# Causal attention front: projections and V cut into pieces, with the score fills set between them

### What is the reference?

```python
x = x + _L0_attn_a_ref(_layernorm(x), wq, wk, wv, wo)   # 32 query heads, 8 key/value heads
x = x + _L0_ffn_ref(...)
x = x + _L0_attn_b_ref(...)                             # selective scan
x = x + _L0_ffn_ref(...)
x = x + _L1_attn_a_ref(_layernorm(x), wq, wk, wv, wo)   # 32 query heads, 1 key/value head
x = x + _L1_ffn_ref(...)
...
# a causal attention:
q = (x @ wq).reshape(b, s, NH, HD)      # HD = 16
k = (x @ wk).reshape(b, s, NKV, HD)
v = (x @ wv).reshape(b, s, NKV, HD)
scores = jnp.where(causal, jnp.einsum('bihd,bjhd->bhij', q, repeat(k)) * SCALE, -inf)
out = jnp.einsum('bhij,bjhd->bihd', jax.nn.softmax(scores, axis=-1), repeat(v))
return out.reshape(b, s, NH * HD) @ wo
```

### What was edited?

The projections become four pieces of one 128-feature product each ("pk" three times, then "proj"), and V becomes eight pieces of one token tile each ("vt"). Seven projections now come first, then three fills and one piece of V in turn until both batches of V are done (the eighth piece has one fill before it), then one fill, projection 7 and projection 8 with a fill after each of their first two products, the first nmt, and projection 9. The st steps and all that follows are as before, and so is the arithmetic. The waits of a projection stand before each of its pieces.

```diff
--- before.py
+++ after.py
@@ -215,10 +215,24 @@
                 if n >= NF and n % NF == NMT_BEHIND - 1:
                     ahead.append(("nmt", n // NF - 1))
             ahead += [None] * NMT_BEHIND + [("nmt", GROUPS - 1)]
-            steps = [("proj", i) for i in range(6)]
-            steps += ahead[:6] + [("proj", 6)] + ahead[6:14] + [("proj", 7)] + ahead[14:NF] + [("v", 0)]
+            def projected(*which):
+                return [x for i in which for x in [("pk", i, k) for k in range(KC - 1)] + [("proj", i)]]
+
             done = NF + NMT_BEHIND + 1
-            steps += ahead[NF:done] + [("proj", 8), ("v", 1), ("proj", 9)]
+            steps = projected(*range(7))
+            pieces = [("vt", n, t) for n in range(BATCH) for t in range(NTB)]
+            for n, piece in enumerate(pieces):
+                steps += ahead[3 * n:min(3 * n + 3, NF)] + [piece]
+                if piece[2] == NTB - 1:
+                    steps.append(("v", piece[1]))
+            early = ahead[NF:done - 1]
+            steps.append(early.pop(0))
+            for i in (7, 8):
+                for piece in projected(i):
+                    steps.append(piece)
+                    if piece[0] == "pk" and piece[2] < 2:
+                        steps.append(early.pop(0))
+            steps += [ahead[done - 1]] + projected(9)
             for u in range(UNITS):
                 want = min(len(ahead), NF + NMT_BEHIND + 1 + -(-(u + LEAD) * (NF + 1) // PER))
                 steps.append(("st", u))
@@ -301,10 +315,10 @@
             m, kv = am[s], KV[s]
             group = HEADS // kv
             for step in STEPS:
-                if step[0] == "proj":
-                    i = step[1]
+                if step[0] in ("pk", "proj"):
+                    i, k = step[1], step[2] if step[0] == "pk" else KC - 1
                     kind, mm, b = PROJ[i]
-                    a = ring_of(step)
+                    a = ring_of(("proj", i))
                     if kind == "k":
                         pe.wait_ge(m["wk"], DMA)
                     elif s == ATTN_A:
@@ -315,21 +329,21 @@
                     w = a_wk_sb[:, :, 0:kv * HD] if kind == "k" else a_wq_sb[:, :, mm * P:mm * P + P]
                     if a >= NA:
                         pe.wait_ge(m["ring"], a - NA + 1)
-                    for k in range(KC):
-                        last = nc.tensor.matmul(PS[0:w.shape[2], ABANKS[a % NA], :], w[:, k, :], XT[:, k, b * SEQ:b * SEQ + SEQ],
-                                                start=k == 0, stop=k == KC - 1)
-                    last.then_inc(m["fill"], 1)
-                    transposes(pe, s, BEHIND[s].get(i, ()))
-                elif step[0] == "v":
-                    n = step[1]
+                    last = nc.tensor.matmul(PS[0:w.shape[2], ABANKS[a % NA], :], w[:, k, :], XT[:, k, b * SEQ:b * SEQ + SEQ],
+                                            start=k == 0, stop=k == KC - 1)
+                    if step[0] == "proj":
+                        last.then_inc(m["fill"], 1)
+                        transposes(pe, s, BEHIND[s].get(i, ()))
+                elif step[0] == "vt":
+                    n, t = step[1:]
                     pe.wait_ge(m["wv"], DMA)
                     pe.wait_ge(xt_ready, NT * s + NTB * (n + 1))
-                    for t in range(NTB):
-                        for k in range(KC):
-                            last = nc.tensor.matmul(PS[:, OB if n == 0 else 5, t * kv * HD:(t + 1) * kv * HD],
-                                                    XT[:, k, (n * NTB + t) * P:(n * NTB + t + 1) * P], a_wv_sb[:, k, 0:kv * HD],
-                                                    start=k == 0, stop=k == KC - 1)
-                    last.then_inc(m["v_ps"], 1)
+                    for k in range(KC):
+                        last = nc.tensor.matmul(PS[:, OB if n == 0 else 5, t * kv * HD:(t + 1) * kv * HD],
+                                                XT[:, k, (n * NTB + t) * P:(n * NTB + t + 1) * P], a_wv_sb[:, k, 0:kv * HD],
+                                                start=k == 0, stop=k == KC - 1)
+                    if t == NTB - 1:
+                        last.then_inc(m["v_ps"], 1)
                 elif step[0] == "fill":
                     g, f = step[1:]
                     b, h0 = g * GH // HEADS, g * GH % HEADS
```

### What does the profiler show before the change?

One profiled execution on the slowest core, in us unless ns is written; L12 is line 12 of the kernel. 1 busy time (PEld: TensorE's weight loads), 2 busy tenths in 40 slices (PEclk: granted clock), 3 DMA queues, 4 the chain that ended last, 5 costly groups with the idle time before them and its releaser, 6 DMA issues.

```text
span 1568.7 us, 20799 instructions
## 1 busy us (share of the span) xinstructions
PE 1305.1 (83%) x8212; PEld 625.9 (40%) x8212; DVE 1004.4 (64%) x1289; ACT 520.7 (33%) x918; POOL 765.8 (49%) x826
## 2 busy tenths in 40 slices
PE   7899999995587879974877889789999988967558
PEld 3545535431232324421333335335455344435454
DVE  3477743577999996569999975444777344004843
ACT  2056543115444441045444421011664511111111
POOL 5344334202999995019999973142443353001203
PEclk9999999996798989967898999898999999977558
DMA  6560001115000000141000012045200020855001
GB/s 191 160 148 3 2 2 28 59 47 222 8 7 14 7 14 14 34 169 68 7 14 7 1 31 55 0 110 121 51 3 3 2 81 26 125 101 73 4 3 54
DMA packets 75232, 81.10 MB, mean 52 GB/s; under 512 B 12192, under 2 KB 62752, under 8 KB 72960
## 3 DMA queue, kind: packets, MB, share of 16 engines
q1 hardware_dynamic: 73600, 79.38, 20.0%
q0 software_dynamic: 1536, 0.40, 0.1%
HBM read 62.79 MB, written 16.58 MB: 51 GB/s over the span
## 4 chain that ended last, share of the span: by engine, by line
PE 49%; POOL 26%; DVE 13%; issue 6%; DMA 3%; ACT 3%; SPq 0%; DVEq 0%; ACTq 0%; POOLq 0%
POOL arena L1066 11%; POOL Wg L1066 5%; PE PS L319 5%; PE PS L395 5%; PE PS L351 4%; POOL arena L1038 4%; PE PS L382 4%; PE PS L919 4%; PE PS L898 3%; PE PS L751 3%; PE PS L1263 3%; PE PS L629 3%; DMA heads_qkv<-arena 2%; POOL Wg L1038 2%; PE PS L423 2%
## 5 line engine op out<-in xcount | busy, mean ns | idle before, releaser
L497 DVE TENSOR_REDUCE nmf<-PS 128x1 f32<-128x384 f32 (+3 forms) x352 | 203.6, 635 | 42.2 <-PE PS L353 42.1
L469 ACT ACTIVATE arena<-PS 128x1024 f32<-128x1024 f32 (+3 forms) x256 | 172.3, 707 | 146.2 <-PE PS L382 145.8
L949 PE MATMUL PS<-arena,ident 128*128 128x512 f32 x336 | 175.0, 658 | 49.0 <-POOL arena L1038 49.0
L1066 POOL TENSOR_TENSOR arena<-arena 128x1024 f32<-128x1024 f32 x84 | 195.7, 2351 | 2.2 <-DVE arena L1141 1.4
L587 POOL TENSOR_SCALAR_AFFINE_SELECT arena<-arena 128x256 f32<-128x256 f32 x256 | 103.0, 408 | 174.3 <-ACT arena L469 155.6
L1019 ACT ACTIVATE PS<-arena 128x511 f32<-128x511 f32 x256 | 165.7, 679 | 49.9 <-DVE arena L1152 30.0
L949 PE MATMUL PS<-Wg,ident 128*128 128x512 f32 x176 | 100.9, 716 | 75.0 <-DVE Wg L1156 39.9
L351 PE MATMUL PS<-arena 96*128 96x384 bf16 (+3 forms) x512 | 130.8, 305 | 9.9 <-DVE arena L488 5.2
L1152 DVE TENSOR_TENSOR_SCAN PS<-PS,arena 128x1024 f32<-128x1024 f32 x54 | 123.3, 2284 | 10.1 <-POOL arena L1066 9.2
L949 PEld LDWEIGHTS PS<-arena,ident 128*128 128x128 f32 x336 | 68.7, 211 | 148.0 <-issue 78.9
L898 PE MATMUL PS<-XT,arena 128*128 128x512 f32 x256 | 125.7, 607 | 0.0
(11 more groups left out here) (175 smaller groups left out, 2317.9 us busy)
## 6 DMA issues: line engine op xcount, KB each, us to landing
arena<-bc_dram SPq DMA_DIRECT2D x16, 1024.0 KB, 12.1
arena<-in_m_win SPq DMA_DIRECT2D x32, 256.0 KB, 2.7
split_q<-arena SPq DMA_DIRECT2D x48, 128.0 KB
arena<-split_q SPq DMA_DIRECT2D x16, 384.0 KB, 4.8
heads_qkv<-arena SPq DMA_DIRECT2D x24, 256.0 KB, 2.3
arena<-heads_qkv SPq DMA_DIRECT2D x12, 512.0 KB, 9.8
arena<-split_q SPq DMA_DIRECT2D x16, 256.0 KB, 5.6
X<-in_x SPq DMA_DIRECT2D x4, 512.0 KB, 5.7
```

The costliest lines, as they stand in the source:

```text
L469: nc.scalar.activation(PT[:, v % 2, 2 * pair:2 * pair + 2, 0:w], PS[:, 2 + u % 2 * 2:4 + u % 2 * 2, 0:w], ACT.Exp, scale=SCALE).then_inc(m ...
L497: nc.vector.tensor_reduce(nmf[:, g % 2, qt, h:h + n], PS[:, ABANKS[a % NA], 0:n * (qt + 1) * P].rearrange("p (h n) -> p h n", h=n), AX.X, ...
L949: last = nc.tensor.matmul(PS[:, 4 + k % 2, :], ident[:, :], chunk_buffer(q)[:, e, :], start=False, stop=c == NCH - 1 and e == 1)
L1066: nc.gpsimd.tensor_tensor(chunk_buffer(q), dtu[:, k % 2, :].unsqueeze(1).broadcast_to([P, 2, SEQ]), Bbc[:, 2 * c:2 * c + 2, :], ALU.mult). ...
```

### What were the times without the change?

| What | Value |
|---|---|
| Measured time, median of 3 runs | 1565.76 us (1564.05 to 1569.86) |
| Profiled execution | 1570.47 us, span 1568.7 us |
| PE / VectorE / ScalarE / GpSimd busy | 83% / 64% / 33% / 49% of the span |
| Chain that ended last | PE 49%, POOL 26%, DVE 13%, issue 6% |
| L319 (projections), PE | 160 records, 77.6 us, mean 636 ns |
| L329 (V), PE | 128 records, 18.0 us, mean 297 ns |
| L497 (row maxima of the fills), DVE | 352, 203.6 us, mean 635 ns |

### Did it help?

The kernel now needs 0.65% more time.

The changed kernel takes 1578.24 us (median of 22 runs, 1565.28 to 1583.51) against 1566.47 us for the kernel before, run beside it. The ratio is 1.0065, with a 95% interval of 1.0051 to 1.0079: slower, by 10 to 12 us, under 1% but clear of the noise. The profiled execution took 1579.79 us, span 1578.1 us.

The account below looks back on a forecast made before the run. The prediction blamed lost overlap, neither PE nor VectorE alone. The first attention's stretch falls from 40.6 to 36.5 us (38 with busy queues), the second's by 3 to 5: together 5 to 9, less a clock dip, giving 1560.0 us (1553.5 to 1565.5).

Parts of the forecast that it names:

- What is lost before is overlap: Stretch from sixth projection to first st step: neither PE (36.21 of 40.60 us) nor VectorE (17.98) alone explains its length.
- a dip: A clock dip after the fills was to take some of the 5 to 9 us gain; the stretch had 0.92.
- The 22 fills: Fills need 12.7 us of VectorE, at 0.58 each; both V's (7.1 us) go under that; 14 us estimated.
- New waits of about 2.4 us: At projections 7 and 8: projection 8's first product needs projection 7's bank drained, which fills standing first hid before.
- About 8 us from the end of projection 8 to the first st step: POOL splits projection 8 after its drains, then issues three DMAs (1.80 us), landing some 2 later: about 8 against 4.
- busy queues: First attention's stretch up to the first st step: 38 us with busy DMA queues, about 36.5 otherwise.
- The second attention has the same steps: Second attention: same steps without the memset and with cheaper V products, 3 to 5 us less.
- its way to slower: Thin fills and V pieces drop PE to 1.2 GHz, last three projections cost double: about 1570 us; slower chance 0.07.
- A sum of 5 to 9 us gained: Both attentions' gains together come to 5 to 9 us, of which a clock dip takes some.

### Why was the prediction wrong?

The kernel was forecast at 1560.0 us (1553.5 to 1565.5), with slower by over 0.5% at 0.07. It came out at 1578.24 us, 0.65% slower than before. The main cause is that two losses, of 14.0 and 10.2 us, outweigh what the new order saves, about 7 us in each of the two attentions' fronts up to the last projection:

1. **A wait for the row maxima, 8.06 us in the first attention and 5.90 us in the second.** The first score product that feeds an exponential (the first st step) needs them. Their transpose (nmt) now has one projection of 3.45 us between it and that product, where before it had two projections and a V. With the transpose moved ahead of the last three projections, both waits vanished and the kernel took 1557.89 us.
2. **A lower clock in the second attention's stretch of fills and V pieces, about 10 us.** There a V product has 16 columns, and the granted clock was 0.59 (1.00 in the first attention, where it has 128). With these products widened to 128 columns the clock was 1.00, the stretch 16.30 instead of 24.70 us, the front up to its last projection 56.8 instead of 67.0, and the kernel took 1568.32 us. Thin products do not bring the drop by themselves: with 16 columns and the transpose moved forward the profiled execution kept 1.00. What else it takes is open.

With both cures the kernel took 1549.28 us.

Step by step:

- *What is lost before is overlap.* Right in part. Some 3 us of the 7 gained in the first attention are the clock instead: in the front before, one projection took 5.37 us and one V 4.96, at a granted clock of 0.67 and 0.75, where another projection and the other V took 3.67 and 3.73 at 1.00. That the new order kept 1.00 there was luck, as the forecast counted on a dip; why it did is not shown.
- *The 22 fills (the short score products for the row maxima) and all of V take 14 us together.* Right for the first attention: 14.75 us (41.67 to 56.42), at full clock. The pieces themselves cost nothing: four projections cut in pieces took 13.90 us in a row.
- *New waits of about 2.4 us, as projection 8 needs the bank of projection 7 drained.* The number came out, in part by luck: that wait took 1.49 us, and another 0.88 us ahead of projection 7, for the reduce of a fill, had not been named.
- *About 8 us from the end of projection 8 to the first st step, with the maxima's DMAs landing some 2 us after their issue.* Here the first step failed. It was 12.08 us (68.04 to 80.12). GpSimd's part was sized well, about 4.1 us forecast to the start of the issue and 4.70 measured. The landing was mis-sized: 5.96 us instead of 2, and 5.38 in the second attention. The forecast allowed 1.5 us for busy queues (38 us instead of 36.5), but GpSimd's delay moves these DMAs to where the Q parts of projection 8 come back from DRAM: DMA share 0.89 in the wait. With GpSimd told to issue the maxima before its split of projection 8, the landing was 2.23 us in the first attention, at a share of 0.19. The Trainium skill ("DMA: Bandwidth & Descriptors", "Queues, rings and completion order") says that each DMA engine takes turns between the queues that have work, a packet at a time. The two landings agree with that, though no run here shows the turns themselves.
- *The second attention has the same steps, with cheaper V products, and gets 3 to 5 us shorter.* This step failed by more. Its front, up to the first st step, went from 64.19 to 72.93 us. Fewer columns did not make a V piece cheaper even at full clock (1.06 us for 16 columns, 1.11 for 128), and in the stretch with them PE fell, after two pieces at full clock, to the 1.2 GHz level (0.50 from 1057.6 to 1076.3), where a piece took 1.83 us. The forecast held such a drop as its way to slower, at 1570 us, with a chance of 0.07, low against what the trace before showed: the second front before had already run at 0.61 for the 8.80 us from its first V on, and the forecast read a clock in the first attention alone (0.92). The drop also came elsewhere than forecast, in the fills and V pieces and in half of projection 7, while the last two projections ran at full clock. The Trainium skill ("TensorE: Matmul & The Clock Gate", "What's actually happening") puts it so: "the default state is throttled, and activity releases the throttle". The traces here agree only in part: the clock went from 0.59 to 1.00 when the products were widened from 16 to 128 columns, but PE was busy for 23.29 of the 24.70 us at 0.59.
- *A sum of 5 to 9 us gained.* The gain up to the last projection was there in the first attention (7 us), and in the second once its V products were widened (56.8 us instead of 64.3 before). It was forecast net of a wait half as long, and with a clock that cost next to nothing.

### What carries over to other kernels?

Work that is moved off the path can have been the cover of something else: before V is taken from behind a transfer, add up that transfer's whole route (drain, the queue of the issuing engine, issue, landing amid what else is then in flight) and see what is left in front of the reader. If two calls share a list of steps, price each with its own shapes, and read the granted clock in each one's own window. Products with few columns are not cheap fillers: here 16 columns cost as much as 128 (1.06 and 1.11 us for a piece of V at full clock), and in a stretch with them the clock fell for the fills between them too.

### What did the runs show of the hardware that was not expected?

- The last of the same three 8 KB DMAs (those of the row maxima) landed 2.23 us after the issue at a DMA share of 0.19 and 5.96 us after it at 0.89; moving them 2.3 us earlier relative to the transpose in front of them was worth 6 us of wait.
- PE did more work in less time: eight times as many columns in the V products took 8.4 us off the stretch (24.70 to 16.30 us) and 10 us off the kernel.
- The lower clock did not come in every execution. With the transpose ahead of three projections and 16-column V products, the profiled execution kept 1.00 in the second front and took 1550.01 us, while five of the eight took 1557.77 to 1561.75 at a lower mean clock; with those products widened to 128 columns as well, all four runs lay within 1547.98 to 1551.46 us.
- The wait of 8.06 us had a second price: the granted clock was 0.51 in the 6.70 us after it. It cost little: from the first st step to the second it took 6.70 us, against 6.31 in the kernel before, and against 5.87 at a clock of 0.72 after the wait of 2.01 us.
